# Layer norm centred by a matrix on TensorE, with ScalarE squaring, and the engines' lists written anew

## The chip, the cores and the metric

The kernel runs on the 8 cores of one Trainium2 chip. Each core takes 640 of the 1024 tokens of one of 4 sequences (two cores share a sequence and overlap). A time is in device microseconds, that of the slowest core. Engines: PE is TensorE (PEld its weight loads), DVE VectorE, ACT ScalarE, POOL GpSimd, SP SyncE.

## The reference

First one causal attention of width 128 with a residual and a layer norm, then six layers, then a last layer norm. `shift` delays the upper 64 of 128 features by one token. One layer:

```
q, k, v = split(shift(x) @ Wqkv)                       # 16 heads of 64
q, k = rotary(l2norm(q) * q_scale), rotary(l2norm(k) * k_scale)
x = softmax(8 q k^T, windows of 32 with one look back) @ v @ Wo + x
h = shift(x)
mu, var = h.mean(-1), ((h - mu) ** 2).mean(-1)
xn = (h - mu) / sqrt(var + 1e-5) * g + b
a, gate = split(xn @ W1 + b1)
x = (a * gelu(gate)) @ W2 + b2 + x
```

## The kernel before

Tokens go in tiles of 128: 5 tiles a layer, 30 tiles `T` in all. One tile's attention is a chain of pieces, each a small function on one engine that waits for semaphores and signals its own:

- `fetch` rounds the shifted x into a high part (ACT) and a low part (DVE); `project_k`, `project_q`, `values` (PE, lines 646 to 648) multiply each by the weights in three products.
- `square_k`, `square_q` (ACT), `sum_k`, `sum_q`, `floor_k`, `floor_q` (DVE), `norm_k`, `norm_q` (POOL, power −0.5, lines 471 and 476) give the l2 norms; `rotate_*` (DVE) and `add_k`, `add_q` (POOL) the rotary embedding; `scale_k` (DVE) and `scale_q` (POOL, line 489) multiply the norms in.
- `turn_k`, `turn_q` transpose (PE, line 625) into two PSUM banks used in turn, from which ACT copies (`copy_k` in four copies, `copy_q` in two). `scores(T, j)` writes a mask into bank 4 + j by a product with the identity (line 682) and adds the 16 small products of half the heads (line 686). `top` (DVE) finds maxima, `lower` (PE, line 697) adds their negatives, `exps` (ACT) takes exponentials.
- `turn_p`, `copy_p`, `weigh` (PE, line 707), `total`, `inverse`, `share` (DVE, the division, line 1309), `turn_o`, `copy_o`, `outputs` (PE, line 716), `add_x` (DVE, line 1314).

The feed-forward part runs by chunks `f` of 2, 2 and 1 tiles, 18 in all: `shift` (DVE), `mean` (PE, line 724, a product with a matrix of 1/128 into bank 4), `centre` (DVE, line 1327, the difference), `squares` (POOL, line 494), `variance` (PE, line 730), `add_eps` (DVE), `deviation` (POOL, power −0.5, line 500), `diagonal` (DVE), `spread` (PE, line 737), `normed` (DVE, line 1346), `gain` (ACT, two copies), `low_part` (DVE), `up` (PE, lines 750 to 752, three parts), `gates` (ACT), `hidden` (DVE, line 1356), `down` (PE, line 761), `add_y` (DVE, line 1363). Weights of the next layer are rounded on ACT (`round_weights`) and split on POOL (`split_weights`, line 338) a piece at a time.

Each engine runs its own list in order, so a piece waits for all that stands ahead of it on its engine. In the middle of the program the list is a loop over steps: in each step an engine calls its pieces with the tile or chunk that has that delay, and `at_tile`, `at_chunk`, `at_weights` leave out what lies outside. TensorE in one step of the middle works on the projections of tile T, the scores of T − 1 and the weighing of T − 2. The first and last tiles are written out call by call, in another order at the end. A chunk belongs to the steps with T mod 5 equal to 4, 1 and 3; its centring comes one step earlier.

## Time and profile before

| | |
|---|---|
| median of 3 runs | 622.73 us (622.13 to 622.94) |
| profiled execution | 622.78 us |
| its span on the slowest core (core 0) | 621.0 us |
| spans of the 8 cores | 617.1 to 621.0 us |
| PE busy | 568.1 us, 91% of the span |
| PEld busy | 468.6 us, 75% |
| DVE busy | 506.8 us, 82% |
| POOL busy | 467.4 us, 75% |
| ACT busy | 413.5 us, 67% |
| chain that ended last | PE 45%, POOL 24%, DVE 15%, issue 11% |

Busy shares are averages over the whole span; the first 45 us (first attention) and the last 40 us (no more tiles to overlap) are emptier than the middle. The chain that ended last is followed back from the last instruction to whatever released each step.

### The profile page before, as it was taken

Reading aid. Unit: us, or ns where it says so; the run is one execution under the profiler, and the core shown is the slowest. Engines: PE = TensorE matmul, PEld = TensorE weight load, DVE = VectorE, ACT = ScalarE, POOL = GpSimd, SP = SyncE. Lnnn points to the kernel's source line nnn. Section 1 sums busy time; section 2 is a strip of 40 time slices with the busy share of each in tenths; the row PEclk is TensorE's granted clock in tenths of the full one; section 3 lists DMA queues with packets and bytes.
Section 4 is the critical chain, followed back from the end, with each engine's and each line's share of the span. In section 5 each row is a group of like instructions: output and inputs, shape, how many; then the busy total and the mean of one; then the engine's idle time right before and its main releaser. Section 6 shows DMA issues by size and latency. Waiting matters only on the chain.

```text
span 621.0 us, 17685 instructions; the slowest of 8 cores (617.1 to 621.0 us)
## 1 busy us (share of the span) xinstructions
PE 568.1 (91%) x6675; PEld 468.6 (75%) x6675; DVE 506.8 (82%) x872; ACT 413.5 (67%) x696; POOL 467.4 (75%) x234
## 2 busy tenths in 40 slices
PE   5955899999999999999999999999999989999984
PEld 2654678878788888788787888788887768787873
DVE  0757799899898899898798998798988888998454
ACT  3612576877777768677858678767687847676741
POOL 7446898887788877888876988877898787777411
PEclk9967999999999999999999999999999999999996
DMA  8320434334333354433344343243333213223200
GB/s 230 97 86 13 107 88 104 91 89 132 89 92 91 80 117 104 102 94 93 81 114 119 93 103 78 73 123 109 89 98 82 52 40 74 79 69 82 70 2 21
DMA packets 34590, 55.09 MB, mean 89 GB/s; under 512 B 9806, under 2 KB 14156, under 8 KB 34508
## 3 DMA queue, kind: packets, MB, share of 16 engines
q1 hardware_dynamic: 31258, 50.45, 32.2%
q10 hardware_dynamic: 3250, 3.52, 2.0%
q8 instruction: 55, 0.90, 0.7%
q14 instruction: 27, 0.22, 0.1%
HBM read 22.14 MB, written 0.33 MB: 36 GB/s over the span
## 4 chain that ended last, share of the span: by engine, by line
PE 45%; POOL 24%; DVE 15%; issue 11%; ACT 3%; DMA 1%; SPq 0%; DVEq 0%; POOLq 0%; ACTq 0%
PE ps L625 10%; POOL rn L476 7%; POOL rn L471 7%; PE ps L686 6%; POOL t L489 5%; PE ps L716 4%; PE ps L646 3%; PE ps L761 3%; DVE t L1236 3%; PE ps L707 3%; PE ps L648 3%; PE ps L647 3%; DVE t L1232 2%; DVE ss L1264 2%; PE ps L750 2%
## 5 line engine op out<-in xcount | busy, mean ns | idle before, releaser
L471 POOL TENSOR_TENSOR rn<-ss,half 128x16 f32<-128x16 f32 x30 | 87.3, 2910 | 19.3 <-DVE ss L1273 17.9
L476 POOL TENSOR_TENSOR rn<-ss,half 128x16 f32<-128x16 f32 x30 | 87.1, 2904 | 13.7 <-DVE ss L1277 13.7
L1232 DVE TENSOR_TENSOR t<-ps,rot 128x1024 f32<-128x1024 f32 x60 | 73.1, 1219 | 17.9 <-ACT sq L952 13.6
L480 POOL TENSOR_TENSOR t<-t 128x1024 f32<-128x1024 f32 x30 | 73.0, 2433 | 12.8 <-DVE t L1236 12.7
L484 POOL TENSOR_TENSOR t<-t 128x1024 f32<-128x1024 f32 x30 | 71.1, 2371 | 13.2 <-DVE t L1236 13.0
L1236 DVE TENSOR_TENSOR t<-ps,rot 128x512 f32<-128x512 f32 x120 | 76.6, 680 | 0.0
L625 PE MATMUL ps<-ident,t 128*128 128x128 f32 x480 | 66.1, 278 | 6.9 <-POOL t L489 5.9
L975 ACT COPY kpad<-ps 64x512 f32<-64x512 f32 x120 | 69.7, 580 | 3.8 <-PE ps L625 1.5
L625 PEld LDWEIGHTS ps<-ident,t 128*128 128x128 f32 x480 | 54.6, 142 | 19.0 <-POOL t L489 10.2
L686 PE MATMUL ps<-kpad,qT 128*32 128x128 f32 x1920 | 64.9, 276 | 0.0
L646 PE MATMUL ps<-wqk_lo,xs_hi 128*128 128x512 f32 x120 | 55.2, 460 | 10.0 <-DVE xs_lo L1213 10.0
L686 PEld LDWEIGHTS ps<-kpad,qT 128*32 128x32 f32 x1920 | 48.8, 110 | 16.4 <-issue 16.4
L489 POOL TENSOR_TENSOR t<-t,rn 128x1024 f32<-128x1024 f32 x30 | 57.1, 1904 | 4.5 <-POOL rn L476 0.4
L707 PE MATMUL ps<-vbd,pT 128*32 128x128 f32 x1920 | 58.6, 274 | 1.8 <-DVE ysh L1346 1.7
L707 PEld LDWEIGHTS ps<-vbd,pT 128*32 128x32 f32 x1920 | 50.9, 110 | 12.1 <-issue 10.7
L716 PEld LDWEIGHTS ps<-oT,wo 128*128 128x128 f32 x480 | 57.9, 192 | 1.3 <-issue 0.6
L716 PE MATMUL ps<-oT,wo 128*128 128x128 f32 x480 | 58.6, 276 | 0.2 <-ACT oT L935 0.2
L935 ACT COPY pT<-ps 128x512 f32<-128x512 f32 x60 | 32.6, 589 | 33.3 <-PE ps L625 33.1
L935 ACT COPY oT<-ps 128x512 f32<-128x512 f32 x60 | 32.5, 589 | 32.2 <-PE ps L625 32.2
L1000 ACT ACTIVATE prob<-ps 128x512 f32<-128x512 f32 x60 | 35.7, 598 | 24.0 <-PE ps L697 23.7
L1287 DVE TENSOR_REDUCE nmax<-ps 128x8 fp32r<-128x512 f32 x60 | 41.2, 686 | 10.0 <-PE ps L686 9.2
L648 PE MATMUL ps<-wqk_hi,xs_hi 128*128 128x512 f32 x120 | 49.0, 409 | 0.0
(133 smaller groups left out, 1428.9 us busy)
## 6 DMA issues: line engine op xcount, KB each, us to landing
vbd<-vsb SPq DMA_DIRECT2D x480, 64.0 KB, 2.0
raw<-in_wqkv SPq DMA_DIRECT2D x18, 512.0 KB, 3.8
rot<-in_rot SPq DMA_DIRECT2D x6, 640.0 KB, 5.2
wo<-in_wo ACTq DMA_DIRECT2D x5, 512.0 KB, 3.5
raw<-in_w SPq DMA_DIRECT2D x6, 341.0 KB, 3.2
qk_sc<-in_qk_sc SPq DMA_DIRECT2D x6, 128.0 KB, 5.6
w<-in_w ACTq DMA_DIRECT2D x5, 128.0 KB
t<-in_xT SPq DMA_DIRECT2D x1, 512.0 KB, 3.2
```

The source lines that it names most:

```text
L471: nc.gpsimd.tensor_tensor(rn[:, T % 2, 1, :], ss[:, T % 2, 1, :], half[:, :], ALU.pow).then_inc(k_norm, 1)
L476: nc.gpsimd.tensor_tensor(rn[:, T % 2, 0, :], ss[:, T % 2, 0, :], half[:, :], ALU.pow).then_inc(q_norm, 1)
L480: nc.gpsimd.tensor_tensor(t1[:, 1, :], t1[:, 1, :], t2[:, 1, :], ALU.add).then_inc(k_added, 1)
L484: nc.gpsimd.tensor_tensor(t1[:, 0, :], t1[:, 0, :], t2[:, 0, :], ALU.add).then_inc(q_added, 1)
L489: nc.gpsimd.tensor_tensor(by_head(t1[:, 0, :]), by_head(t1[:, 0, :]), per_head(rn[:, T % 2, 0, :]), ALU.mult).then_inc(q_ready, 1)
L625: mm = nc.tensor.transpose(ps[:, bank, m * P:(m + 1) * P], src[:, o:o + P], ident[:, :])
L646: nc.tensor.matmul(ps[:, bank, :], xs_hi[:, T % 2, :], lo, start=True, stop=False)
L686: mm = nc.tensor.matmul(ps[w * WIN:(w + 1) * WIN, 4 + j, (m % 4) * P:(m % 4 + 1) * P], qT[:, T % 2, m, w * WIN:(w + 1) * WIN], kpad[:, m, ...
L707: mm = nc.tensor.matmul(ps[w * WIN:(w + 1) * WIN, 4 + m // 4, (m % 4) * P:(m % 4 + 1) * P], pT[:, m, w * WIN:(w + 1) * WIN], vbd[:, T % 2, ...
L716: mm = nc.tensor.matmul(ps[:, 1, 0:P], wo[:, m, :], oT[:, m, :], start=(m == 0), stop=(m == PAIRS - 1))
L1232: nc.vector.tensor_tensor(by_head(t1[:, g, :]), src, cos, ALU.mult).then_inc(done, 1)
L1236: nc.vector.tensor_tensor(by_head(t2[:, g, :])[:, :, e:e + DH // 2], src[:, :, DH // 2 - e:DH - e], sin, ALU.mult).then_inc(done, 1)
```

## The change

`centre_w` is the identity minus 1/128 everywhere, so one product on TensorE (`centre`) gives the centred values. ScalarE reads them out of bank 4 twice: `squares` and `keep_centred`. DVE's difference and GpSimd's square are gone. `variance` and `spread` write the other half of bank 4, and `variance` waits for both reads. `masks` puts both halves' masks into banks 4 and 5 ahead of `turn_o` and of both `scores`. The lists that were written out for the first and last tiles are gone: each engine has one loop for all tiles, with its pieces in a new order, and the rest of the first attention is called from it at fixed steps. The offsets in it (`s - 73`) matter only between pieces of one engine.

On TensorE, in the middle of the program, the turn of q, the masks and the scores of tile 9, before (`t` is q after rotation, `on` the weighed values):

```order
L625 MATMUL ps<-ident,t 128x128 x8
L682 MATMUL ps<-maskw,identb 128x512
L686 MATMUL ps<-kpad,qT 32x128 x16
L625 MATMUL ps<-ident,on 128x128 x8
L682 MATMUL ps<-maskw,identb 128x512
L686 MATMUL ps<-kpad,qT 32x128 x16
L697 MATMUL ps<-nmax,identr 128x512
```

and now:

```order
L598 MATMUL ps<-ident,t 128x128 x8
L652 MATMUL ps<-maskw,identb 128x512 x2
L598 MATMUL ps<-ident,on 128x128 x8
L663 MATMUL ps<-kpad,qT 32x128 x32
L674 MATMUL ps<-nmax,identr 128x512
L693 MATMUL ps<-oT,wo 128x128 x8
```

The two masks stand together, the turn of the output follows, and all 32 score products run in one go.

On TensorE, from the last product of the values of tile 10 on, the layer norm's first product and the variance, before:

```order
L648 MATMUL ps<-wv_hi,xs_hi 128x512
L724 MATMUL ps<-ysh,mean_w 128x256
L697 MATMUL ps<-nmax,identr 128x512
L646 MATMUL ps<-wqk_lo,xs_hi 128x512
L647 MATMUL ps<-wqk_hi,xs_lo 128x512
L648 MATMUL ps<-wqk_hi,xs_hi 128x512
L646 MATMUL ps<-wqk_lo,xs_hi 128x512
L647 MATMUL ps<-wqk_hi,xs_lo 128x512
L648 MATMUL ps<-wqk_hi,xs_hi 128x512
L730 MATMUL ps<-mean_c,sqc 128x1 x2
```

and now (three more rows of the first half of the values ahead of it):

```order
L619 MATMUL ps<-wv_lo,xs_hi 128x512
L620 MATMUL ps<-wv_hi,xs_lo 128x512
L621 MATMUL ps<-wv_hi,xs_hi 128x512
L701 MATMUL ps<-ysh,centre_w 128x256
L619 MATMUL ps<-wv_lo,xs_hi 128x512
L620 MATMUL ps<-wv_hi,xs_lo 128x512
L621 MATMUL ps<-wv_hi,xs_hi 128x512
L674 MATMUL ps<-nmax,identr 128x512
L708 MATMUL ps<-mean_c,sqc 128x1 x2
L619 MATMUL ps<-wqk_lo,xs_hi 128x512
```

The centring moved from behind both halves of the values to between them, and the variance from behind the projection of k to ahead of it.

On DVE, in a step with a chunk of one tile: the maxima (`nmax`), the sums of squares and floors (`ss`), the hidden products (`gl`), before:

```order
L1287 TENSOR_REDUCE nmax<-ps 128x8
L1264 TENSOR_REDUCE ss<-sq 128x16
L1287 TENSOR_REDUCE nmax<-ps 128x8
L1356 SCALAR_TENSOR_TENSOR gl<-ps,vec,gl 128x128 x2
L1273 TENSOR_SCALAR ss<-ss 128x16
L1356 SCALAR_TENSOR_TENSOR gl<-ps,vec,gl 85x128
L1269 TENSOR_REDUCE ss<-sq 128x16
L1314 TENSOR_TENSOR yT<-ps,xT 128x128
L1363 SCALAR_TENSOR_TENSOR xT<-ps,vec,yT 128x128
L1277 TENSOR_SCALAR ss<-ss 128x16
L1320 COPY ysh<-yT 64x256
L1321 COPY ysh<-yT 64x256
```

and now:

```order
L1128 TENSOR_REDUCE nmax<-ps 128x8
L1105 TENSOR_REDUCE ss<-sq 128x16
L1110 TENSOR_REDUCE ss<-sq 128x16
L1192 SCALAR_TENSOR_TENSOR gl<-ps,vec,gl 128x128 x2
L1192 SCALAR_TENSOR_TENSOR gl<-ps,vec,gl 85x128
L1114 TENSOR_SCALAR ss<-ss 128x16
L1155 TENSOR_TENSOR yT<-ps,xT 128x128
L1161 COPY ysh<-yT 64x256
L1162 COPY ysh<-yT 64x256
L1199 SCALAR_TENSOR_TENSOR xT<-ps,vec,yT 128x128
L1128 TENSOR_REDUCE nmax<-ps 128x8
```

The sum for q and all hidden products moved ahead of the floor of k's sums, the second maximum to the end behind the shift and the addition.

The core of the diff:

```diff
@@ at_tile, at_chunk, at_weights @@
-            if 3 <= T < ALL - 5:
+            if 0 <= T < ALL:
...
-            if f is not None and NCH <= f < NCH * (LAYERS - 1):
+            if f is not None:
...
-            if l is not None and 2 <= l < LAYERS - 1:
+            if l is not None:
@@ gpsimd @@
-                def squares(f):
-                    w = chunk_cols(f)[1]
-                    pool.wait_ge(xc_ready, f + 1)
-                    nc.gpsimd.tensor_tensor(sqc[:, 0:w], xc[:, 0:w], xc[:, 0:w], ALU.mult).then_inc(sqc_ready, 1)
...
-                rest_of_first(); add_k(0); add_q(0); norm_k(0); norm_q(0)
...
+                for s in STEPS:
+                    at_chunk(s - 104, deviation)
+                    if s == 21:
+                        keep_next(TILES - 1)
+                    if s == -3:
+                        keep(TILES - 3)
+                    at_chunk(s - 186, last_deviation)
+                    at_tile(s - 105, norm_q)
+                    at_weights(s - 104, split_weights, V_PIECE)
+                    at_tile(s - 105, scale_q)
+                    at_weights(s - 105, split_weights, K_PIECE)
+                    at_tile(s - 104, add_k)
+                    at_weights(s - 105, split_weights, W1_PIECE)
+                    at_weights(s - 105, split_weights, Q_PIECE)
+                    at_tile(s - 104, add_q)
+                    at_tile(s - 104, norm_k)
+                    if s == 3:
+                        keep_next(TILES - 2)
@@ tensor @@
+                def masks(T):
+
+                    mask = maskw[:, 0:512] if T % TILES == 0 else maskw[:, 512:1024]
+                    for j in range(2):
+                        take(pe, 4 + j, (exp_done, 2 * T + j + 1))
+                        nc.tensor.matmul(ps[:, 4 + j, :], identb[:, :], mask, start=True, stop=True)
...
                 def scores(T, j):
 
                     o = T % SLOTS * P
-                    take(pe, 4 + j, (exp_done, 2 * T + j + 1))
                     pe.wait_ge(copied["q"], 2 * T + j + 1)
                     pe.wait_ge(copied["k"], (2 * T + j + 1) * COPIES["k"])
                     pe.wait_ge(k_carried, T // SLOTS + 1)
-                    mask = maskw[:, 0:512] if T % TILES == 0 else maskw[:, 512:1024]
-                    nc.tensor.matmul(ps[:, 4 + j, :], identb[:, :], mask, start=True, stop=True)
...
-                def mean(f):
+                def centre(f):
 
                     cols = chunk_cols(f)[1]
                     pe.wait_ge(ysh_ready, 2 * f + 2)
                     take(pe, LN_BANK, (xr_ready, f + 1))
-                    nc.tensor.matmul(ps[:, LN_BANK, 0:cols], mean_w[:, :], ysh[:, 0:cols], start=True, stop=True).then_inc(mean_done, 1)
+                    nc.tensor.matmul(ps[:, LN_BANK, 0:cols], centre_w[:, :], ysh[:, 0:cols], start=True, stop=True).then_inc(centred, 1)
 
                 def variance(f):
 
+                    pe.wait_ge(xc_ready, f + 1)
                     pe.wait_ge(sqc_ready, f + 1)
                     for j in range(chunk_cols(f)[1] // P):
-                        mm = nc.tensor.matmul(ps[:, LN_BANK, j:j + 1], sqc[:, j * P:(j + 1) * P], mean_c[:, 0:1], start=True, stop=True)
+                        mm = nc.tensor.matmul(ps[:, LN_BANK, FCOLS + j:FCOLS + j + 1], sqc[:, j * P:(j + 1) * P], mean_c[:, 0:1], start=True, stop=True)
                     mm.then_inc(var_done, 1)
 
                 def spread(f):
 
                     pe.wait_ge(diag_ready, f + 1)
                     for j in range(chunk_cols(f)[1] // P):
-                        mm = nc.tensor.matmul(ps[:, LN_BANK, j * P:(j + 1) * P], ones[:, :], diag[:, j * P:(j + 1) * P], start=True, stop=True)
+                        mm = nc.tensor.matmul(ps[:, LN_BANK, FCOLS + j * P:FCOLS + (j + 1) * P], ones[:, :], diag[:, j * P:(j + 1) * P], start=True, stop=True)
                     mm.then_inc(rb_done, 1)
...
+                for s in STEPS:
+                    at_chunk(s - 50, variance)
+                    at_tile(s - 50, project_k)
+                    at_tile(s - 52, turn_p, 0)
+                    at_tile(s - 52, turn_p, 1)
+                    at_chunk(s - 50, spread)
+                    if s == 50:
+                        turn_x(4)
+                    at_tile(s - 50, project_q, 0)
+                    at_tile(s - 51, turn_k, 0)
+                    at_tile(s - 51, turn_k, 1)
+                    if s == 30:
+                        turn_x(3)
+                    if s == 17:
+                        turn_x(2)
+                    at_tile(s - 50, project_q, 1)
+                    at_tile(s - 52, weigh)
+                    at_tile(s - 51, turn_q, 0)
+                    at_tile(s - 51, turn_q, 1)
+                    at_chunk(s - 50, up, 0)
+                    at_tile(s - 51, masks)
+                    at_tile(s - 52, turn_o, 0)
+                    at_tile(s - 52, turn_o, 1)
+                    if s == -2:
+                        last_values()
+                    at_tile(s - 51, scores, 0)
+                    at_tile(s - 51, scores, 1)
+                    at_chunk(s - 50, up, 1)
+                    at_chunk(s - 50, up, 2)
+                    at_chunk(s - 52, last_turn)
+                    at_tile(s - 51, lower, 0)
+                    at_tile(s - 52, outputs)
+                    at_chunk(s - 50, down)
+                    at_tile(s - 50, values, 0)
+                    at_chunk(s - 49, centre)
+                    at_tile(s - 50, values, 1)
+                    if s == -3:
+                        last_probs()
+                    at_tile(s - 51, lower, 1)
@@ scalar @@
+                def squares(f):
+                    cols = chunk_cols(f)[1]
+                    act.wait_ge(centred, f + 1)
+                    nc.scalar.activation(sqc[:, 0:cols], ps[:, LN_BANK, 0:cols], ACT.Square).then_inc(sqc_ready, 1)
+
+                def keep_centred(f):
+                    cols = chunk_cols(f)[1]
+                    act.wait_ge(centred, f + 1)
+                    after(act, xr_ready, f)
+                    nc.scalar.copy(xc[:, 0:cols], ps[:, LN_BANK, 0:cols]).then_inc(xc_ready, 1)
...
+                for s in STEPS:
+                    at_tile(s - 55, fetch_one_of, 0)
+                    at_tile(s - 56, copy_v, 0)
+                    at_tile(s - 58, next_wo)
+                    at_chunk(s - 56, next_ff)
+                    at_tile(s - 57, exps, 1)
+                    at_weights(s - 55, round_weights, V_PIECE)
+                    at_tile(s - 57, copy_p, 0)
+                    if s == 27:
+                        x_out(3)
+                    at_tile(s - 57, copy_p, 1)
+                    at_tile(s - 55, square_k)
+                    at_chunk(s - 55, gain)
+                    at_tile(s - 56, copy_k, 0)
+                    at_tile(s - 56, copy_k, 1)
+                    if s == 55:
+                        x_out(4)
+                    at_tile(s - 55, square_q)
+                    at_tile(s - 56, copy_q, 0)
+                    if s == -3:
+                        x_out(1)
+                    at_tile(s - 56, copy_q, 1)
+                    at_chunk(s - 55, gates, 0)
+                    if s == 17:
+                        x_out(2)
+                    at_tile(s - 54, fetch_one_of, 1)
+                    at_weights(s - 55, round_weights, K_PIECE)
+                    at_weights(s - 55, round_weights, Q_PIECE)
+                    at_tile(s - 54, fetch_one_of, 3)
+                    at_tile(s - 57, copy_o, 0)
+                    at_tile(s - 57, copy_o, 1)
+                    at_tile(s - 55, carry_k)
+                    at_chunk(s - 55, gates, 1)
+                    at_weights(s - 55, round_weights, W1_PIECE)
+                    at_chunk(s - 55, gates, 2)
+                    at_tile(s - 56, exps, 0)
+                    at_tile(s - 54, fetch_one_of, 2)
+                    at_tile(s - 54, fetch_one_of, 4)
+                    at_chunk(s - 54, squares)
+                    at_chunk(s - 54, keep_centred)
@@ vector @@
-                def centre(f):
-                    cols = chunk_cols(f)[1]
-                    dve.wait_ge(mean_done, f + 1)
-                    dve.wait_ge(ysh_ready, 2 * f + 2)
-                    nc.vector.tensor_tensor(xc[:, 0:cols], ysh[:, 0:cols], ps[:, LN_BANK, 0:cols], ALU.subtract).then_inc(xc_ready, 1)
...
+                for s in STEPS:
+                    at_tile(s - 73, fetch_one_of, 3)
+                    at_tile(s - 73, fetch_one_of, 4)
+                    at_chunk(s - 112, last_normed)
+                    at_tile(s - 73, fetch_one_of, 2)
+                    at_tile(s - 74, floor_q)
+                    at_tile(s - 73, fetch_one_of, 0)
+                    if s == 29:
+                        moments_and_norm(TILES - 1)
+                    at_tile(s - 74, copy_v, 1)
+                    at_chunk(s - 73, add_eps)
+                    at_tile(s - 70, next_rot)
+                    at_chunk(s - 73, diagonal)
+                    at_tile(s - 74, scale_k)
+                    at_chunk(s - 73, normed)
+                    at_tile(s - 75, total)
+                    at_tile(s - 75, inverse)
+                    at_tile(s - 73, rotate_k0)
+                    at_tile(s - 73, rotate_k1)
+                    at_chunk(s - 73, low_part)
+                    at_tile(s - 75, share)
+                    at_tile(s - 73, rotate_q0)
+                    at_tile(s - 73, rotate_q1)
+                    at_tile(s - 74, top, 0)
+                    if s == 22:
+                        moments_and_norm(TILES - 2)
+                    at_tile(s - 73, sum_k)
+                    at_tile(s - 73, sum_q)
+                    if s == -3:
+                        last_probs()
+                    at_chunk(s - 73, hidden, 0)
+                    at_chunk(s - 73, hidden, 1)
+                    at_chunk(s - 73, hidden, 2)
+                    at_chunk(s - 75, last_sum)
+                    at_tile(s - 73, floor_k)
+                    at_tile(s - 75, add_x)
+                    at_chunk(s - 72, shift)
+                    at_chunk(s - 73, add_y)
+                    at_tile(s - 74, top, 1)
+                    at_tile(s - 72, fetch_one_of, 1)
@@ constants @@
-    return {"ident": eye, "identb": bf16(eye), "ones": np.ones((P, P), f), "mean_w": np.full((P, P), 1.0 / DIM, f),
+    return {"ident": eye, "identb": bf16(eye), "ones": np.ones((P, P), f), "centre_w": eye - np.full((P, P), 1.0 / DIM, f),
```

## Rows read from the trace of the kernel before

**Rows 1.** Busy us (instructions) of PE, PEld, DVE, ACT, POOL in one layer; clock, DMA, GB/s.

```profile
236.80:327.20 90.40, 87.42 (x1097) 73.67 (x1092) 79.94 (x135) 67.01 (x113) 74.63 (x36) 1.00 0.39 98
```

**Rows 2.** Who waited for whom in that layer: us in total, times, longest.

```profile
PEld ps L625 <- POOL t L489: 2.2, 3, 1.0
...
PEld ps L646 <- DVE xs_lo L1213: 1.3, 2, 0.7
...
PEld ps L682 <- DVE on L1309: 1.2, 2, 0.6
...
PE ps L707 <- DVE ysh L1346: 0.5, 2, 0.3
```

**Rows 3.** GpSimd in order of time around one chunk: start, us, what [idle before].

```profile
227.88 2.91 POOL L471 TENSOR_TENSOR rn<-ss,half 128x16 f32<-128x16 f32 x1
...
231.26 0.61 POOL L494 TENSOR_TENSOR sqc<-xc 128x256 f32<-128x256 f32 x1 [0.47 <-DVE xc L1327]
...
233.10 0.70 POOL L500 TENSOR_TENSOR rstd<-var,half 128x2 f32<-128x2 f32 x1 [1.23 <-DVE var L1332]
...
233.77 2.90 POOL L476 TENSOR_TENSOR rn<-ss,half 128x16 f32<-128x16 f32 x1
...
236.81 1.90 POOL L489 TENSOR_TENSOR t<-t,rn 128x1024 f32<-128x1024 f32 x1
```

**Rows 4.** Weight loads of TensorE in order of time, around the scores.

```profile
224.39 0.86 PEld L625 LDWEIGHTS ps<-ident,on 128*128 128x128 f32 x8 [0.20 <-issue]
...
225.21 0.10 PEld L682 LDWEIGHTS ps<-maskw,identb 128*128 128x128 bf16 x1
...
225.62 0.81 PEld L686 LDWEIGHTS ps<-kpad,qT 128*32 128x32 f32 x32 [0.32 <-issue]
...
226.63 0.19 PEld L697 LDWEIGHTS ps<-nmax,identr 128*128 128x128 f32 x1 [0.20 <-issue]
```

**Rows 5.** In order of time: the values, the sum, the shift and the mean.

```profile
228.63 0.19 PEld L646 LDWEIGHTS ps<-wv_lo,xs_hi 128*128 128x128 f32 x1
...
228.94 0.29 DVE L1314 TENSOR_TENSOR yT<-ps,xT 128x128 f32<-128x128 f32 x1
...
229.59 0.29 DVE L1321 COPY ysh<-yT 64x256 f32<-64x256 f32 x1
...
229.93 0.39 PEld L724 LDWEIGHTS ps<-ysh,mean_w 128*128 128x128 f32 x2
```

**Rows 6.** Groups by line and shape: busy us, mean ns of one, idle before.

```profile
L1269 DVE TENSOR_REDUCE ss<-sq 128x16 f32<-128x1024 f32 x30 | 36.2, 1206 | 0.4 <-ACT sq L957 0.4
...
L1356 DVE SCALAR_TENSOR_TENSOR gl<-ps,vec,gl 128x256 f32<-128x256 f32 x24 | 10.5, 476 | 0.0
...
L338 POOL TENSOR_TENSOR wv_lo<-raw,wv_hi 128x1024 fp32r<-128x1024 f32 x6 | 14.3, 2386 | 0.0
...
L1017 ACT ACTIVATE gl<-ps,vec 128x256 f32<-128x256 f32 x24 | 11.4, 480 | 0.2
```

**Rows 7.** In order of time: q's product on GpSimd, and its turn on TensorE.

```profile
307.11 1.90 POOL L489 TENSOR_TENSOR t<-t,rn 128x1024 f32<-128x1024 f32 x1
...
311.96 0.42 PEld L625 LDWEIGHTS ps<-ident,t 128*128 128x128 f32 x4 [0.20 <-issue]
```

**Rows 8.** TensorE at the head: the fourth turn of x, the first projection.

```profile
42.70 0.45 PE L589 MATMUL ps<-ident,xn 128*128 128x128 f32 x1 [0.45 <-ACT xT L889]
...
44.93 0.77 PE L646 MATMUL ps<-wqk_lo,xs_hi 128*128 128x512 f32 x1
```

**Rows 9.** The tail in order of time.

```profile
603.44 0.30 PEld L724 LDWEIGHTS ps<-ysh,mean_w 128*128 128x128 f32 x2 [0.43 <-DVE ysh L1321]
...
605.14 1.53 PE L761 MATMUL ps<-gl,w 128*128 128x256 f32 x6
...
613.67 0.35 DVE L1363 SCALAR_TENSOR_TENSOR xT<-ps,vec,yT 128x128 f32<-128x128 f32 x1 [1.76 <-PE ps L761]
...
617.29 1.36 DVE L1391 TENSOR_SCALAR xnat<-xnat,ag,rs 128x128 f32<-128x128 f32 x5
```

398 lines of the change are left out of this document (16 added, 382 removed).

## The prediction

> **What bounds the kernel now.** I read the stretches first, layer by layer, then who waited for whom inside one layer, then the order of time around one feed-forward chunk, then both ends. A layer of five tiles repeats every 90.4 us, and TensorE's matmuls fill 87.42 of them at the full granted clock [rows 1]; the reader is to see that DVE (79.94) and GpSimd (74.63) have room on average and TensorE has hardly any. What is left to win is in the waits of that layer: the turn of q waits for GpSimd in three steps of five (2.2 us), the scores' mask for the division on DVE (1.2), the projection of k for the low part of x (1.3), and the weighing of v for the layer norm's product (0.5) [rows 2], 5.2 us in all. So this is a kernel at TensorE's own pace with some 5 us a layer to be had, and just as easily a kernel in which any new wait on TensorE shows at once.
>
> The wait for GpSimd has one cause. Between its two powers, at 227.88 and 233.77, GpSimd does the chunk's squares (0.61) and the power of the variance (0.70), and stands still 0.47 and 1.23 us around them [rows 3]: 233.77 − 230.79 = 2.98 us of its path in each chunk step, and the product for q that TensorE waits for (236.81, 1.90 us) comes that much later.
>
> **The change, part by part.**
>
> *Masks ahead of scores.* Today a mask load at 225.21 delays the first score load to 225.62, 0.41 us, and 0.20 us pass behind a run of scores before the next load (225.62 + 0.81 = 226.43, then 226.63) [rows 4]; this happens twice a tile. In pairs, the second mask is one more stream of 512 columns, 0.22 us (six such products stand between 228.63 and 229.93 [rows 5]: 1.30 / 6), and the gap behind the first scores goes: 0.19 + 0.20, less some 0.09 because the pair still ends in a gap before the turn of the output. I take 0.3 us a tile, 1.5 a layer; between 0 (hidden in a wait for the division) and 2.0.
>
> *Squares off GpSimd.* Its stop shrinks to the wait for the variance and 0.70 us. In the new order the variance is asked for ahead of the next projection of k, so I find its power only 0.4 us earlier than today, but by then TensorE itself comes later (below), so the three waits of 2.2 us are gone. What stands against it: the split of the value weights now comes ahead of the product for q once a layer, 2.386 us [rows 6]. Today that product begins at 307.11 and ends at 309.01, and TensorE takes it at 311.96 [rows 7]: 2.95 us of cover, of which my walk finds all but 0.3 us used up. If the scores before it ran later, it would cost up to the whole 2.4.
>
> *Spread earlier.* It follows the turn of the probabilities, so the 0.5 us that the weighing waited [rows 2] goes; the low part of x is about 0.4 us a layer nearer.
>
> *Centring.* DVE loses its subtraction, TensorE's product costs the same with the other matrix. But it now stands behind one half of the values, not two. Today the outputs release the sum at 228.94, the shift of the second half runs from 229.59 to 229.88, and the mean's load is issued at 229.93, just when both halves (from 228.63) are through [rows 5]. With one half, 0.65 us, TensorE would be there at 229.28: a wait of about 0.6. Two chunks of three pay it (the third has the down projection as cover): 1.1 us a layer. Bounds: 0 if something earlier held TensorE anyway, 0.9 if the sum and shift are queued behind the new DVE order.
>
> *Squares and copy on ScalarE.* No row shows a square of 256 columns out of PSUM; the nearest is the gate function of the same shape, 480 ns [rows 6]. Two of these, 0.96 us, follow the product, and the variance waits for both. Meanwhile TensorE does half the values and one lowering, some 0.9 us. Walking each step I get waits of 0.35, 0.1 (a chunk of one tile) and 0.65 us (where ScalarE first fetches the next tile): 1.1 a layer; between 0 and 2.4.
>
> The Trainium skill has a rule on this place (Perfetto Trace Analysis, section Optimizing Tensor Performance, Matmuls): independent groups of products should rotate through different PSUM banks so that emptying one overlaps the next. The change does less of that, since the centred values stay in the scores' bank until two reads are through. No run here shows by itself what that costs.
>
> *The rest of the lists.* The division's result comes later because the total (a sum like the 1.206 us one [rows 6]) stands behind the normalisation: the wait of masks grows from 1.2 to some 2.3 us a layer, +1.1. On ScalarE the gain stands ahead of all four copies of k, and the second turn of q needs a bank that they empty: +0.9. On DVE the floor of k's sums stands behind the sum for q and three hidden products; I find GpSimd's first power about 1 us later in such a step and its second one on time, so 0.
>
> *Per layer:* saved 1.5 + 2.2 + 0.5 + 0.4 = 4.6; added 1.1 + 1.1 + 0.3 + 1.1 + 0.9 = 4.5. Net −0.1, and with 27 of 30 tiles in such layers (5.4 layers) −0.5 us. The two sums nearly cancel, and each carries errors of one or two us a layer; that is where the range comes from.
>
> *Head.* Today all five turns of x stand ahead of the first projection: the fourth starts at 42.70, the projection only at 44.93, after the fifth [rows 8]. Now only four do, so the projection can start when the fourth is through (0.45 us), near 43.15: −1.8. The copies and sums behind it move along; I take −1.9, between 0 and −3.
>
> *Tail.* Three effects. The last sums of the first two chunks no longer stand behind the last addition (613.67, then 617.29 for the norms [rows 9]); of 3.6 us some 1.9 remain: −1.7. The last centring now stands behind the down projection of the chunk before (it was issued at 603.44, the down projection at 605.14 [rows 9]): +2.2. The step of the last tile's turns has no projections of k and q left, 12 products of 0.22 us; I count half of these 2.6 us, as GpSimd sets the other half: −1.2. Together −0.7, between −3 and +3.
>
> **Sum:** the profiled execution took 622.78 us (span 621.0, 1.8 around it), within 0.05 of the median 622.73. 622.78 − 0.5 − 1.9 − 0.7 = **619.7 us**. About 0.2% (1.25 us) is what can be told from no change here, so this would count as faster.
>
> **Rivals.**
>
> 1. *The new waits are hidden.* If ScalarE's two reads are shorter than a gate function, and the sum and shift find TensorE held elsewhere, then a layer saves up to 4.6 and pays 1 to 2: −3 a layer, 619.7 − 15 = 604 at the end, 611 for half. For: TensorE's order is otherwise nearly the old one, and GpSimd's 2.98 us stop [rows 3] was real. Against: 5.2 us of waits were all there was.
>
> 2. *GpSimd or DVE becomes the bound: slower.* Mechanism: the floor of k's sums stands behind the sum for q (1.206) and up to three hidden products (0.476 each [rows 6]) that wait for gates, which come later because two of the up projections now stand behind the scores. GpSimd's two powers (2.9 each) and, once a layer, the split of 2.386 follow before q's product. It decides in the last step of a layer as soon as the cover of 2.95 us [rows 7] is used up, and in the chunk steps with a 0.70 us power at once, since there TensorE waits for GpSimd already today [rows 2]. Priced at 1.2 us in two of the three chunk steps and 1 us for the split: 3.4 a layer that my sum lacks, 5.4 × 3.4 = 18 at most (638), and 629 for about half.
>
> 3. *TensorE stands at the variance: slower.* This is the skill's rule as a mechanism of this kernel: the bank is not free until both reads are through, and if they come late in every chunk (0.96 us each, nothing hidden) and each centring waits 0.9, a layer pays 3 × 0.96 + 2 × 0.9 = 4.7 where I have 2.2: +2.5 × 5.4 = 13.5, 633. Against: in one step of three the down projection covers it.
>
> 4. *Nothing measurable:* layers come out 0.5 us dearer than my walk, which leaves out small delays of some 0.05 us at each hand-over; 619.7 + 2.7 = 622.4.
>
> **How the numbers follow.** My forecast (617 to 621.5): 0.28. Rival 1 (below 617): 0.20. Rival 4 (621.5 to 624): 0.20. Rival 2: 0.20, rival 3: 0.12, both above 624. So faster 0.48, same 0.20, slower 0.32. Cases of both signs hold most of the chance; the forecast's own range is 617 to 621.5. For 8 in 10 I go down to 609 (past half of rival 1) and up to 631 (past half of rival 2, most of rival 3).
>
> **What would show it.** Right: a layer of 90.0 to 90.6 us; no wait of the turn of q for GpSimd; new waits of the centring for the shift (about 0.6 us, twice a layer) and of the variance for ScalarE (0.1 to 0.65 us); the first projection near 43.1 us; about 1.7 us less between the last addition and the last norms. Wrong: a layer below 89 with neither new wait (rival 1); turns of q that wait for GpSimd in the last step of a layer, or first powers over 1.5 us later (rival 2); waits at the variance of about 1 us in every chunk (rival 3).

## The result, and the profile after

The changed kernel takes 620.24 us in the median of 21 runs, the one before 623.08 us beside it. Runs that a lower clock of a whole die, or a time over 1.5% above the fastest, marks as slow are left out of every ratio; for the change it is 0.9948, 95% interval 0.9932 to 0.9964. That is 0.5% faster, beyond the 0.2% that can be told from no change. The forecast was 619.7 us. Its runs scatter: most lie between 616.2 and 622.9 us, where those of the kernel before lie between 622.0 and 623.7. The profiled execution took 622.86 us, and the spans of its eight cores lie between 611.0 and 621.1 us.

So the cores have to be read apart. GpSimd's product for q runs once per tile, and its starts cut each core's span into three parts: the head up to tile 0, 24 tiles in the middle, and the rest. Worked out from the start times in the traces:

```
                    start of tile 0   tiles 0 to 24    tile 24 to the end
before, 8 cores     59.6 to 62.3      426.9 to 427.9   129.9 to 131.7
change, core 0      57.97             424.05           129.98
change, core 6      56.87             424.53           129.60
change, core 4      57.52             430.98           130.00
change, core 3      57.89             433.79           129.42
```

The head is shorter on all eight cores, by some 2.5 us in the median. The middle is about 3.5 us shorter on cores 0 and 6 and up to 6 us longer on others, and the slowest core sets the time.

**An undisturbed layer (core 0).** The stretch of one layer, columns as in [rows 1], and who TensorE's weight loads waited for in it, as in [rows 2]:

```profile
158.41:248.03 89.62, 87.74 (x1091) 73.80 (x1089) 79.42 (x132) 68.70 (x119) 73.98 (x32) 1.00 0.38 99
```

```profile
PEld ps L652 <- DVE on L1150: 1.4, 3, 0.6
PEld ps L701 <- DVE ysh L1162: 1.4, 3, 0.8
PEld ps L619 <- DVE xs_lo L1054: 1.0, 2, 0.5
...
PEld ps L674 <- DVE nmax L1128: 0.8, 4, 0.2
PEld ps L708 <- ACT xc L925: 0.7, 2, 0.4
...
PEld ps L715 <- DVE sqc L1173: 0.4, 1, 0.4
PEld ps L598 <- POOL t L487: 0.3, 1, 0.3
```

The layer takes 89.62 us where it took 90.40. The turn of q waits 0.3 us for GpSimd instead of 2.2 [rows 2]; in its place stand the centring's wait for the shift (L701, 1.4), the variance's for ScalarE's copy (L708, 0.7), a slightly longer wait of the masks for the division (L652, 1.4), and two that the prediction did not have, the lowering's for the maxima (L674, 0.8) and the spread's for the diagonal (L715, 0.4). GpSimd between its powers, in order of time, against [rows 3]:

```profile
222.33 2.91 POOL L469 TENSOR_TENSOR rn<-ss,half 128x16 f32<-128x16 f32 x1 [0.87 <-DVE ss L1114]
225.61 0.70 POOL L493 TENSOR_TENSOR rstd<-var,half 128x2 f32<-128x2 f32 x1 [0.36 <-DVE var L1167]
226.28 3.95 POOL L474 TENSOR_TENSOR rn<-ss,half 128x16 f32<-128x16 f32 x1
230.37 1.91 POOL L487 TENSOR_TENSOR t<-t,rn 128x1024 f32<-128x1024 f32 x1
```

From the end of the first power to the second it is now 226.28 − 225.24 = 1.04 us, where it was 2.98. The second power takes 3.95 us here, beside a product on DVE (last section); on this core 27 of 30 take 2.90 to 2.92.

**A disturbed layer (core 3).** Once a layer DVE multiplies the next layer's rotary table by its scales (L345, in `next_rot`), and the table comes by DMA. These are the issue of the second of its two transfers and DVE's product, before and after, both on core 3, in order of time:

```profile
134.54 0.43 SPq L308 DMA_DIRECT2D qk_sc<-in_qk_sc  x1
...
141.58 1.48 DVE L344 TENSOR_TENSOR rot<-rot,qk_sc 128x1280 f32<-128x1280 f32 x1
```

```profile
131.41 0.43 SPq L309 DMA_DIRECT2D qk_sc<-in_qk_sc  x1
...
138.61 1.49 DVE L345 TENSOR_TENSOR rot<-rot,qk_sc 128x1280 f32<-128x1280 f32 x1 [2.86 <-DMA qk_sc<-in_qk_sc]
```

Before, DVE came to it 7.0 us behind the issue; now at 138.61 − 2.86 = 135.75, 4.3 us behind. The change's new list on DVE put it ahead of the diagonal, the product for k and the total, all of which stood ahead of it before. On this core the transfer landed 7.2 us behind its issue (138.61 − 131.41); the page of the profile after gives 6.5 us as the median time to landing, that of before 5.6. On core 0 the same product waits 0.54 us. What follows from a longer one, a layer later on core 3, DVE and then TensorE in order of time:

```profile
232.90 1.49 DVE L345 TENSOR_TENSOR rot<-rot,qk_sc 128x1280 f32<-128x1280 f32 x1 [2.11 <-DMA qk_sc<-in_qk_sc]
...
234.65 2.92 DVE L1123 TENSOR_TENSOR t<-t,rn 128x1024 f32<-128x1024 f32 x1
```

```profile
231.91 1.04 PE L598 MATMUL ps<-ident,prob 128*128 128x128 f32 x8
234.78 0.71 PE L715 MATMUL ps<-sqc,ones 128*128 128x128 f32 x4 [1.83 <-DVE sqc L1173]
...
237.62 1.97 PE L598 MATMUL ps<-ident,t 128*128 128x128 f32 x8 [0.92 <-DVE t L1123]
```

DVE waits 2.11 us for the table; the diagonal behind it comes late, so the spread (L715) makes TensorE stand 1.83 us; the product for k (L1123) comes late too and takes 2.92 us instead of 1.21, since GpSimd's product for q has begun 0.07 us before it (last section), and the turn of k stands 0.92 us more. Then the clock (the seventh value behind the stretch, ahead of DMA share and GB/s), in stretches of the same core:

```profile
232.00:234.00 2.00, 0.94 (x9) 0.71 (x7) 1.10 (x1) 1.40 (x3) 2.00 (x1) 1.00 0.46 139
234.00:236.00 2.00, 1.22 (x6) 1.10 (x7) 2.00 (x3) 0.60 (x1) 1.86 (x2) 0.86 0.43 108
236.00:238.00 2.00, 1.08 (x4) 0.38 (x3) 2.00 (x3) 0.02 (x1) 0.49 (x1) 0.50 0.42 105
...
242.00:244.00 2.00, 2.00 (x54) 1.78 (x47) 0.97 (x3) 0.41 (x1) 1.70 (x1) 0.93 0.80 248
```

TensorE, half idle from 232 to 238, is granted 0.50, the 1.2 GHz level, until past 242. From one product for q on GpSimd to the next but one, around this place, core 3 takes 39.9 us and core 0, whose wait is 0.45 us, 34.7: the wait of 2.11 us costs 5.2. TensorE's standing, 2.75 us, is about half of that; the rest fits the stretch at the lower clock behind it.

The 32 such places on the eight cores fall into two kinds. In the five where DVE waits over 2 us (2.11 to 3.04), the diagonal or the product for k meets GpSimd's product for q and takes about 1.7 us longer, the clock falls to 0.50, and the two steps take 39.9 to 41.2 us. In the others (waits up to 1.34 us) neither happens, and the two steps take at most 35.5 us.

**Head and tail.** The first projection on core 0, against [rows 8], and the tail on core 0 in order of time, against [rows 9]:

```profile
42.01 0.47 PE L619 MATMUL ps<-wqk_lo,xs_hi 128*128 128x512 f32 x1
```

```profile
595.33 0.49 PE L701 MATMUL ps<-ysh,centre_w 128*128 128x128 f32 x2 [0.96 <-DVE ysh L1162]
...
600.16 0.47 PE L728 MATMUL ps<-xn_hi,w_lo 128*128 128x128 f32 x1 [1.74 <-DVE xn_lo L1187]
...
606.44 0.35 DVE L1199 SCALAR_TENSOR_TENSOR xT<-ps,vec,yT 128x128 f32<-128x128 f32 x1 [0.55 <-PE ps L739]
...
608.30 1.36 DVE L1227 TENSOR_SCALAR xnat<-xnat,ag,rs 128x128 f32<-128x128 f32 x5
```

### The profile page after: what moved, and what is told of

Its sections match the earlier page's. It is cut to its first block and busy times, and to the rows that moved or that the text cites. A ratio compares the mean times of both kernels' runs of the same rounds, so it can differ in the third digit from the quotient of the medians.

```text
span 621.1 us, 17660 instructions; the slowest of 8 cores (611.0 to 621.1 us)
## 1 busy us (share of the span) xinstructions
PE 567.8 (91%) x6675; PEld 471.0 (76%) x6675; DVE 504.0 (81%) x854; ACT 421.9 (68%) x732; POOL 458.6 (74%) x216
## 5 line engine op out<-in xcount | busy, mean ns | idle before, releaser
L598 PE MATMUL ps<-ident,t 128*128 128x128 f32 x480 | 68.7, 284 | 2.7 <-POOL t L487 0.9
L663 PE MATMUL ps<-kpad,qT 128*32 128x128 f32 x1920 | 58.6, 274 | 0.1
L663 PEld LDWEIGHTS ps<-kpad,qT 128*32 128x32 f32 x1920 | 50.6, 110 | 5.5 <-issue 4.8
L1128 DVE TENSOR_REDUCE nmax<-ps 128x8 fp32r<-128x512 f32 x60 | 41.2, 687 | 12.0 <-PE ps L663 11.7
L620 PE MATMUL ps<-wqk_hi,xs_lo 128*128 128x512 f32 x120 | 48.6, 405 | 0.0
```

What stands on the lines that cost most here:

```text
L598: mm = nc.tensor.transpose(ps[:, bank, m * P:(m + 1) * P], src[:, o:o + P], ident[:, :])
L663: mm = nc.tensor.matmul(ps[w * WIN:(w + 1) * WIN, 4 + j, (m % 4) * P:(m % 4 + 1) * P], qT[:, T % 2, m, w * WIN:(w + 1) * WIN], kpad[:, m, ...
```

## The experiments

Nearly all are built on the first one, which takes the late table out; its cores agree, so small differences can be read. Ratios are to the kernel before, in five rounds each; a difference in us between two experiments is that of their ratios and uncertain by about 1 us.

**1. The table's product one tile later.**

```
-                    at_tile(s - 70, next_rot)
+                    at_tile(s - 71, next_rot)
```

> The change, with DVE's product of the rotary table moved one tile later (and nothing else). Theory (the table lands too late): DVE's product no longer waits for the table's DMA, no core shows a layer step of 23 to 25 us or a granted clock of 0.50 inside the layers, all cores have spans of 611 to 613.5 us, and the time is 613 us, within 1 us in all runs. Rival (the long steps come from DVE and GpSimd working at once, as in the 2.92 us product for k beside GpSimd's 1.90 us one): the long steps stay on some cores and the time stays between 616 and 622.

615.7 us, ratio 0.9882 (0.9867 to 0.9897), spans of 609.9 to 612.7 us. DVE never waits for the table, and tiles 0 to 24 take 422.9 to 423.25 us on every core. So the late table cost the changed kernel 0.66% (about 4 us) and caused its scatter. The edit also moves the product itself, but on core 0, where it waited 0.54 us at most, the middle gains only 1.1 us, on core 3 10.9. The rival is not a cause of its own: DVE and GpSimd did meet in the long steps, but only behind a late table.

The spans are no longer than expected, but the time is 2.7 us higher than the 613 us: 1.8 us lie around the slowest core's span, and both ends differ between cores, the head by 1.7 us and the part behind tile 24 by 2.8. That part takes 129.4 to 130.0 us on four cores and 131.9 to 132.2 on the four on which the granted clock falls at the last weighing, which then takes 3.64 us instead of 1.96.

**2. The kernel before with its table's product early**, ahead of DVE's product for k.

```
+                    at_tile(s - 53, next_rot)
                     at_tile(s - 57, scale_k)
                     at_chunk(s - 56, add_eps)
                     at_tile(s - 58, total)
                     at_chunk(s - 56, diagonal)
-                    at_tile(s - 53, next_rot)
```

> The kernel before, with the product of the rotary table moved ahead of DVE's product for k in the chunk step, some 4.3 us behind the issue of the table's DMA instead of 7.0. Theory: waits for the DMA of up to 3 us appear on some cores, TensorE's clock falls behind the longest of them, and the time goes from 623 to 624 to 630 with several us between runs. Rival (the old order of work bears such a wait without loss): 622 to 623.5 as before.

633.71 us, ratio 1.0163 (1.0142 to 1.0185). Slower, as expected, but mostly not by the expected path: waits for the DMA appear on every core (0.3 to 3.5 us over the whole span), yet between 130 and 430 us the granted clock falls only on cores 2 and 5, once each for 3.5 us. All cores lose 1.4 to 3.2 us in each of these steps (20.1 became 21.5 to 23.3). Three of core 0's four steps lose 1.4 to 1.5 us with no wait for the table at all, which is the price of the product's own 1.48 us in the way of the product for k. A late table and a table product in the way are two prices.

**3. Masks back inside the scores.**

```
                 def scores(T, j):
+                    take(pe, 4 + j, (exp_done, 2 * T + j + 1))
...
+                    nc.tensor.matmul(ps[:, 4 + j, :], identb[:, :], mask, start=True, stop=True)
...
-                    at_tile(s - 51, masks)
```

> The change with the table's product one tile later, and the masks back inside each half of the scores. Theory (the prediction's 0.3 us a tile): 9 us slower than the same kernel with masks ahead, so near 622; bounds 0 to 11. Rival (the gaps lie in waits that are there anyway): within 1 us of it, 613.

Ratio 1.0094 (1.0079 to 1.011), 2.1% or 13 us above experiment 1: 0.44 us a tile, where 0.3 was forecast. A layer takes 92.0 us instead of 89.4. TensorE's weight loads in order of time, the change on core 0 and then this run on core 0:

```profile
235.99 1.69 PEld L663 LDWEIGHTS ps<-kpad,qT 128*32 128x32 f32 x64 [0.17 <-issue]
237.87 0.19 PEld L728 LDWEIGHTS ps<-xn_hi,w_lo 128*128 128x128 f32 x1 [0.20 <-issue]
```

```profile
239.36 0.81 PEld L659 LDWEIGHTS ps<-kpad,qT 128*32 128x32 f32 x32 [0.32 <-issue]
240.37 0.10 PEld L655 LDWEIGHTS ps<-maskw,identb 128*128 128x128 bf16 x1 [0.20 <-issue]
240.69 0.81 PEld L659 LDWEIGHTS ps<-kpad,qT 128*32 128x32 f32 x32 [0.23 <-issue]
```

With masks ahead, the 64 loads of both halves are one run. With masks between, the run is cut, and TensorE pays a gap going in and coming out of each half.

**4. Squares back on GpSimd**, from ScalarE's copy, ahead of the power of the variance (the first line stood in ScalarE's list, the others are GpSimd's).

```
-                    at_chunk(s - 54, squares)
+                    at_chunk(s - 104, squares)
                     at_chunk(s - 104, deviation)
```

> The change with the table's product one tile later, and the squares back on GpSimd behind ScalarE's copy, ahead of the power of the variance. Theory: GpSimd's stop of about 3 us is back, the turn of q waits for GpSimd again (2 us a layer or more), and the variance waits longer on TensorE, since the square starts after the copy: 6 to 12 us slower than without this edit, 619 to 625. Rival (ScalarE's two reads are the dearer part): no slower, 610 to 614.

Ratio 1.0246 (1.023 to 1.0263), 22 us above experiment 1; a layer takes 92.7 to 94.5 us. The size is two to three times what was expected and the place another. Core 0, who waited, and GpSimd in order of time:

```profile
PEld ps L714 <- issue: 3.2, 2, 1.7
...
PEld ps L714 <- ACT xc L926: 1.0, 1, 1.0
```

```profile
229.55 2.90 POOL L469 TENSOR_TENSOR rn<-ss,half 128x16 f32<-128x16 f32 x1 [0.87 <-DVE ss L1114]
232.42 0.61 POOL L492 TENSOR_TENSOR sqc<-xc 128x256 f32<-128x256 f32 x1
...
234.71 2.90 POOL L474 TENSOR_TENSOR rn<-ss,half 128x16 f32<-128x16 f32 x1
```

The squares stand behind GpSimd's power of 2.90 us, and TensorE stands at the variance (L714) for 4.2 us a layer, up to 1.7 at a time (3.2 of it the profile puts down to issue). GpSimd's stop between its powers is 2.26 us again (234.71 − 232.45), near the old 2.98, and yet the turn of q waits only 0.3 us a layer. In the new order the variance comes before the projections, with no cover, so its squares need an engine that is free at that moment.

**5. Centring behind both halves of the values.**

```
-                    at_chunk(s - 49, centre)
                     at_tile(s - 50, values, 1)
+                    at_chunk(s - 49, centre)
```

> The change with the table's product one tile later (0.988 of the kernel before), and the centring behind both halves of the values, as the mean stood before. Theory (the prediction's: the wait for the shift is what the new place costs, but the variance is then asked for with only a lowering as cover): the wait for the shift falls from 1.4 us a layer to under 0.4, the wait at the variance grows from 0.7 to 2 us a layer or more; the time stays within 3 us. Rival (the wait for the shift is a pure loss): 5 us faster, 0.980. Other rival (GpSimd's power of the variance comes 0.65 us later and TensorE waits for the turns): 5 to 10 us slower.

618.64 us, ratio 0.994 (0.9927 to 0.9953): 3.6 us slower than experiment 1. The wait for the shift is gone, and the one at the variance grew from 0.7 to 2.0 us a layer (core 6), as the theory had it:

```profile
PEld ps L708 <- ACT xc L925: 2.0, 3, 0.9
```

But the 1.4 us that go at the shift and the 1.3 that come at the variance cancel, so they do not make the 3.6 us. These stand in one of a layer's five steps, which takes 18.9 to 19.1 us instead of 18.1 to 18.3; what holds that step was not isolated. The earlier place of the centring is worth its wait.

**6. The value weights' split behind the product for q.**

```
-                    at_weights(s - 104, split_weights, V_PIECE)
                     at_tile(s - 105, scale_q)
+                    at_weights(s - 104, split_weights, V_PIECE)
```

> The change with the table's product one tile later, and the split of the value weights behind GpSimd's product for q instead of ahead of it. Theory (the prediction's 0.3 us a layer): 1.6 us faster, 0.9855 of before; the turn of q no longer waits for GpSimd. Rival (the values of the next layer's first tile need the split, which comes 1.9 us later): 2 to 5 us slower. Second rival (the cover was enough): no difference, 0.988.

615.01 us, ratio 0.9883 (0.9869 to 0.9897): no difference. The wait of the turn of q, 0.3 us, is gone and buys nothing, so it was slack.

**7. The last chunk's centring and variance ahead of the down projection before it; 8. the same, and that chunk's addition (`add_y`) behind the last normalisation.** On DVE the last shift moves up too. The last two lines of the diff are in 8 alone.

```
+                    if s == LAST_CENTRE:
+                        centre(NCH * LAYERS - 1)
+                        variance(NCH * LAYERS - 1)
                     at_chunk(s - 50, down)
...
                     at_chunk(s - 73, normed)
+                    if s == LAST_CENTRE + 25:
+                        add_y(NCH * LAYERS - 2)
```

> The change with the table's product one tile later, and at the end the last chunk's shift ahead of the addition, its centring and variance ahead of the down projection of the chunk before. Theory (the prediction's 2.2 us for this, and the end ran at the lower clock behind the two waits): the span from the last weighing to the end shrinks by 2 to 3.5 us, the time is 2 to 3.5 us less, 0.983 to 0.985 of before. Rival (the tail is set by the last sums and norms): no difference, 0.988.

614.82 us, ratio 0.9882 (0.9868 to 0.9896): nothing won. On core 2 the centring came 1.2 us earlier behind the last weighing, but on DVE the addition, which waits for the down projection, stood ahead of the epsilon of the variance, and the last up projection began 1 us later than without the edit.

> As the run with the other tail, and the addition of the chunk before moved on DVE behind the last normalisation, so that it no longer holds the addition of epsilon up. Theory (in that run the 1.2 us won at the centring were lost again because DVE waited for the down projection ahead of the epsilon): from the last weighing to the first product of the last up projection 13.5 us instead of 14.95, time 1.5 to 3 us less, 0.983 to 0.986 of before. Rival (the last sums or the lower clock behind the waits take it back): no difference, 0.988.

612.89 us, ratio 0.9833 (0.9814 to 0.9852), the best of all: 1.2% better than the change and 1.7% than before. TensorE in order of time on core 2, experiment 1 and this run, and the last stretch of each (granted clock 0.50 and 0.75):

```profile
598.31 0.47 PE L728 MATMUL ps<-xn_hi,w_lo 128*128 128x128 f32 x1 [1.74 <-DVE xn_lo L1187]
...
602.94 1.62 PE L739 MATMUL ps<-gl,w 128*128 128x128 f32 x6 [0.49 <-issue]
```

```profile
596.98 0.33 PE L729 MATMUL ps<-xn_hi,w_lo 128*128 128x128 f32 x1 [1.74 <-DVE xn_lo L1193]
...
599.93 1.56 PE L740 MATMUL ps<-gl,w 128*128 128x128 f32 x6 [0.70 <-issue]
```

```profile
597.00:603.00 6.00, 4.19 (x21) 3.83 (x21) 1.50 (x6) 1.98 (x5) 0.00 (x0) 0.50 0.00 0
```

```profile
597.00:603.00 6.00, 4.26 (x27) 3.47 (x27) 3.09 (x13) 1.10 (x3) 0.70 (x1) 0.75 0.00 0
```

Counted from the last weighing (583.36 and 583.23), the up projection begins after 13.75 us instead of 14.95. Then from up to down it takes 2.95 us instead of 4.63: on this core the clock no longer falls before the last up projection. TensorE's waits from the last centring up to it are 1.05, 0.52 and 1.74 us here and 0.96, 0.52, 1.21 and 1.74 in experiment 1; the down projection has taken the place of the 1.21, ahead of the spread. That alone is not enough: in experiment 7, with the same order on TensorE and a wait of 1.60 us in that place, the clock is at 0.50 there on all eight cores.

Core 2 is the best case. The part behind tile 24 takes 127.0 us on it and 128.8 to 129.2 on the others: on cores 0 and 6 the last up projection still runs at 0.50 (4.63 us), and on the other five the clock falls earlier, at the last weighing (3.6 us instead of 1.95), and is back before the up projection.

**9. The fifth turn of x ahead of the first projection again.**

```
+                    if s == 50:
+                        turn_x(4)
                     at_tile(s - 50, project_k)
```

> The change with the table's product one tile later, and the fifth turn of x back ahead of the first projection. Theory (the prediction's 1.9 us): the first projection starts near 43.9 us instead of 42.0, GpSimd's first product for q comes 1.9 us later, and the time is 1.9 us more, 0.991 of before. Rival (TensorE waits 5.5 us for the low part of x behind the first values anyway): no difference, 0.988.

617.42 us, ratio 0.9926 (0.9912 to 0.994), 2.7 us above experiment 1 by the ratios and 1.7 by the medians. Tile 0's product for q starts at 59.75 to 61.21 us instead of 57.20 to 58.92, some 3 us later; the middle is untouched. Part of that comes back at the end, since here no core has the long end of experiment 1 (129.6 to 130.1 us).

**10. The kernel before with masks ahead; 11. and with both halves of the scores together** (only there the scores move).

```
+                    at_tile(s - 18, masks)
-                    at_tile(s - 18, scores, 0)
                     at_tile(s - 19, turn_o, 0)
                     at_tile(s - 19, turn_o, 1)
+                    at_tile(s - 18, scores, 0)
                     at_tile(s - 18, scores, 1)
```

> The kernel before, with both masks in a pair ahead of each tile's first scores and nothing else changed. Theory (the masks' gain, 0.5 us a tile between the third run's layers and the first's, stands by itself): 13 us faster than before, 0.979. Rival (in the three steps of five in which the turn of q waits for GpSimd, GpSimd sets the pace and takes the gain back): 5 us faster, 0.992, and longer waits of the turn of q for GpSimd. Second rival (all of it is given back): no difference.

624.48 us, ratio 1.0025 (1.0012 to 1.0038): nothing gained, and a little lost. On core 6 the steps of a layer in the loop are the same to 0.1 us; on five of the eight cores one step behind the loop, from tile 23 to 24, is longer (17.7 to 18.0 us before, 19.1 to 20.9 here). In the loop the turn of the output still stands between the halves, so the gaps ahead of the scores stay (2.5 us a layer, 9 times, where they were 2.7, 10 times).

> The kernel before with the masks in a pair ahead of the scores, as in an earlier run, and in 26 tiles of 30 the turn of the output ahead of both halves of the scores, so that their 64 loads follow each other. Theory (the gain of the masks is not theirs: it is the one gap that goes when both halves of the scores run together): the gaps of TensorE ahead of the scores fall from 10 to 5 a layer; two steps of five gain 0.4 to 0.5 us, in the other three the turn of q waits longer for GpSimd: 4 us faster than before, 0.993. Rival (the masks only gain where GpSimd has been relieved): no difference. Second rival (the copies of the output are late now): slower.

625.83 us, ratio 1.0038 (1.0021 to 1.0055). Most of the gaps are gone, and nothing is gained either. Waits in one layer of this run, core 6:

```profile
PEld ps L646 <- DVE xs_lo L1213: 1.3, 2, 0.7
```

```profile
PEld ps L646 <- DVE xs_lo L1211: 1.8, 4, 0.7
...
PEld ps L728 <- DVE ysh L1319: 1.2, 3, 0.5
...
PEld ps L690 <- issue: 0.8, 5, 0.2
```

The first row is the kernel before, the other three this run. The scores' gaps fell from 2.7 to 0.8 us; the low part of x waits 0.5 longer, the mean waits 1.2 for the shift, and the five steps sum to 90.8 us after 90.4. The step from tile 23 to 24 takes 19.1 to 21.1 us. The waits read as if TensorE's gaps in the old lists were cover for DVE; what the runs show is that the masks win only once the rest is rearranged (experiment 3).

**12. The layer norm's products back in their old places**, with DVE's product for k ahead of the epsilon.

```
-                    at_chunk(s - 50, variance)
                     at_tile(s - 50, project_k)
+                    at_chunk(s - 50, variance)
...
                     at_tile(s - 51, turn_k, 1)
+                    at_chunk(s - 50, spread)
...
                     at_tile(s - 50, values, 1)
+                    at_chunk(s - 49, centre)
```

> The change with the table's product one tile later, and the layer norm's products back in the old places: centring behind both halves of the values, variance behind the projection of k, spread behind the turn of k; on DVE the product for k ahead of the addition of epsilon. Theory (the waits for the shift, 1.4 us a layer, and at the variance, 0.7, are a pure price of the new places): 2.1 us a layer less, 11 us, 0.970 of before. Rival (the norm's chain then ends later, GpSimd's power of the variance falls between its two others again, and the turn of q or the weighing waits as before): no faster, 0.986 to 0.995, with waits for GpSimd of 2 us a layer.

640.2 us, ratio 1.0272 (1.0253 to 1.029), 24 us above experiment 1, for the four moves together. The rival had the direction and too small a size. On core 0 a layer takes 93.7 us; the waits at the centring and the variance are gone, and these stand there instead (experiment 1: 1.1, 1.0, 0.3):

```profile
PEld ps L652 <- DVE on L1150: 2.4, 5, 0.7
PEld ps L619 <- DVE xs_lo L1054: 2.3, 5, 0.5
...
PEld ps L598 <- POOL t L487: 1.7, 3, 0.9
```

## Why the prediction came out right, and where its steps did not

The time and the sign were right, but that is luck in good part: two misses of about 4 us each cancelled. A layer of 90.0 to 90.6 us was named as the sign of being right, and it is 89.6 undisturbed and up to 95.4 on core 3.

- **The step that failed: "the rest of the lists".** It followed the total, the gain and the floor, and left out the rotary table's product, which the new list moves up by three operations of DVE, and so towards a DMA. Its wait did not exist in the trace of before, so no row asked for it; the order of instructions showed the move. It cost about 4 us (experiment 1): behind a wait of over 2 us, TensorE stands, DVE meets GpSimd, and the clock falls.
- **Masks, mis-sized.** 0.3 us a tile was taken, 1.5 a layer with a bound of 2.0; taking them back costs 2.6 a layer (experiment 3). The term counted one gap behind the first scores and deducted a rest; with the masks between, there is a gap at both ends of each half. It was also treated as separable: alone it is worth nothing (experiments 10, 11).
- **Squares off GpSimd: the size right, the cause not shown.** The wait of the turn of q fell from 2.2 us to 0.3, and this rest, which the prediction put down to the split, is no loss (experiment 6). But no run shows that the squares decide it: with them back on GpSimd the turn of q still waits only 0.3 us, as TensorE itself now stands at the variance (experiment 4), and with them on ScalarE but the layer norm's products in the old places it waits 1.7 (experiment 12). The place of these products matters more.
- **Centring and variance.** 1.1 + 1.1 us a layer forecast, 1.4 + 0.7 measured. All three chunks wait for the shift, not two, so the down projection was no cover. The variance was too dear, at least in part because the two reads of ScalarE were taken as gate functions of 480 ns; they have these rows in the trace of the change on core 0 (line and shape, busy us, mean ns):

```profile
L919 ACT ACTIVATE sqc<-ps 128x256 f32<-128x256 f32 x12 | 4.6, 385 | 19.1 <-PE ps L701 19.0
L925 ACT COPY xc<-ps 128x256 f32<-128x256 f32 x12 | 4.4, 366 | 0.0
```

- **Masks behind the division, turns of q behind the gain.** +1.1 and +0.9 forecast; the first is +0.2, and no wait of the second shows. The low part of x is 0.3 nearer, as forecast 0.4.
- **The sum of a layer.** The undisturbed layer is 0.8 us shorter, not 0.1, some 4 us over the run. With the measured terms in the forecast's sum it would be about 3 us shorter. Part of the difference stands in waits that had no term: the lowering for the maxima (0.8, where 0.4 stood at the lowering before), the spread for the diagonal (0.4), and 0.4 us more ahead of the turns. So the terms could not simply be added: waits that went in one place came back in another.
- **Head.** −1.9 forecast, −2.5 us at tile 0 in the median; taking one turn back costs 1.7 to 2.7 (experiment 9).
- **Tail.** −0.7 forecast, +0.9 measured on core 0 from the weighing of the tile before the last. The last sums gave their 1.8 (addition to norms, 3.62 to 1.86 us), the centring's later place cost 1.9 of 2.2. The step of the last tile's turns gave 0.1 of 1.2, and the last up projection at half the clock cost 1.2 that no term had.
- **Rivals.** Rival 2's path by the floors and GpSimd does not show, though TensorE's waits for DVE in a layer grew from 3.0 us [rows 2] to some 5. Rival 3's mechanism is real: with the squares on GpSimd TensorE stands 4.2 us a layer at the variance. In the change ScalarE's reads are short enough to keep clear of it. The rule quoted with it (the Trainium skill, Perfetto Trace Analysis, Optimizing Tensor Performance, Matmuls) told the place; the wait there is 0.7 us, cheaper than what the old places cost (experiment 12).

What stays open: which chain holds the old layer at 90.4 us when TensorE's gaps are taken out. The waits that take their place are named above; their cause was not isolated. Nor was the late table's price split by a run into wait, meeting of DVE and GpSimd, and clock.

## What to carry to other kernels

When lists are rearranged, follow every instruction that waits for a transfer and count the time from the transfer's issue to the engine's arrival; a product that never waited had slack, and the move spends it. The Trainium skill says so in one line (DMA: Bandwidth & Descriptors, Rules for kernel authors: issue early, wait late), and here 5.6 to 7.6 us were enough on every core before, and 3.6 to 5.2 mostly were not after. Read the cores one by one: the median of 0.5% hid that the change had won some 7 us and lost 4 of them.

## What the runs showed of the hardware

**A stall of TensorE can cost more than its length, but the waits alone do not say when.** On core 3, 2.75 us of standing (1.83 + 0.92) were followed by a granted clock of 0.50 until past 242 us, and the two steps lost 5.2 us. On cores 1 and 7, where TensorE stood up to 1.05 us at the same place, the clock stayed 1.00 from 130 to 430 us. At the end of experiment 1, cores 0, 2 and 4 stand alike ahead of the last weighing (1.02, 0.23 and 0.88 us): on 0 and 4 the clock falls and the weighing takes 3.64 us, on 2 it takes 1.95.

**DVE and GpSimd hold each other up.** On core 3, DVE's product for k took 2.92 us at 234.65 and 1.21 to 1.23 in its 29 other executions; GpSimd's product for q had begun at 234.58 and ran 1.90 us:

```profile
234.58 1.90 POOL L487 TENSOR_TENSOR t<-t,rn 128x1024 f32<-128x1024 f32 x1
```

It ended at 236.48, and DVE's product 1.09 us later: the one that begins second seems to wait for the whole of the other. A layer earlier on the same core it was the diagonal, 2.12 us where it takes 0.41 to 0.44 in undisturbed steps:

```profile
139.54 2.32 POOL L487 TENSOR_TENSOR t<-t,rn 128x1024 f32<-128x1024 f32 x1
...
140.02 2.12 DVE L1173 TENSOR_TENSOR sqc<-ident,rstd 128x256 f32<-128x256 f32 x1
```

In the other direction, GpSimd's power of 3.95 us at 226.28 on core 0 began while the table's product ran, from 225.98 to 227.47. The Trainium skill describes such a lock (SBUF — State Buffer, SBUF: two separate sides): of a DVE operation with two inputs in SBUF and a GpSimd operation that reads SBUF, whichever starts first keeps the shared ports for its whole instruction. The traces agree for these pairs. In experiment 1, however, the table's product began at 154.57, inside a power of GpSimd that ran from 154.13 to 157.03, and took its usual 1.48 us, and so it is on all eight cores; in the kernel before it began inside a power in the same way. So the rule does not hold against the recorded span of that operation.
